# Norms made in the stage ahead, bias in the output copies, class rows combined first, and a Switch loop that turns its tiles two ahead

## The chip, the cores and the metric

The kernel runs on one core of a Trainium2 chip, as one program of 12,174 recorded instructions. The metric is the device time of one execution in microseconds. Before the change the runs shown took 818.83, 821.6 and 843.23 us, median 821.6.

## The reference

A small vision transformer: four images, width 192, 256 tokens and one class row each.

```python
h = tok(x)                                     # three patch levels, fused, 256 tokens an image
h = concat([cls_tok, h])                       # 257 rows an image
h = h + attention(layernorm(h))                # 12 heads, shared extra keys
h = h + soft_moe(layernorm(h))
h = h + hyena(layernorm(h))
h = h + switch_moe(layernorm(h))
# soft_moe, x of 4 x 257 x 192, 32 experts of 32 slots:
xn = x / |x|;  logits = xn @ normalised phi
d_w = softmax(logits, over slots);  c_w = softmax(logits, over all 1024 expert slots)
slots = d_w' @ xn                               # per expert and image
eo = gelu(slots @ w1 + b1) @ w2 + b2            # b2: one row of 192 for each expert
out = c_w @ eo
# switch_moe: top expert of 8 for each row, capacity 256
out = p * (relu(x @ wi[e]) @ wo[e])
```

## The kernel before

The rows lie in `h` as nine tiles of 128 partitions: tiles 0 to 7 hold the tokens, two to an image, and tile `TAIL` = 8 holds the four class rows, one at each of the partitions 0, 32, 64 and 96. The program is a list of stages, and `run` starts one behind the other with all engines meeting in between: tok (0 to 91 us in the trace), attention (91 to 283), the soft layer's dispatch (283 to 368) and its experts with the combination (368 to 559), the hyena inputs (560 to 605), the hyena mix with the routing of the last layer (605 to 702), and the Switch layer (702 to 820). In a stage each engine runs its own list, written by hand, and lists wait for one another through semaphores; nothing reorders them. `keep_busy(k, pe, bank, n)` puts `n` products of a 128 x 128 by a 128 x 512 bf16 tile on PE whose result nobody reads ("fills" from here on, tile `dense` in the trace).

Attention works through twelve chunks, three to an image. `project` forms the output rows of an image after its third chunk, and DVE adds them to `h`. At the end come the class rows (`cls_sums`, `cls_project`). A `Norm` object then makes the layer norm at the head of the next stage: DVE takes the moments of all nine tiles (L103, L106), GpSimd raises to the power -1/2, DVE normalises into `xn` (L111), PE turns `xn` and ScalarE copies it to `xt`. The dispatch does the same with variants of these lines of its own (L1243 to L1251, L1111), and orders its tiles `TAIL`, 0, 1, ... 7; `logits(n)` (L1141) is the product of a turned tile with phi. The class tile's dispatch weights go to DRAM and come back spread by image as `dwc_spread` (L1104).

In the experts' loop two experts of ring R are in work at once, and DVE copies each expert's output from PSUM to `eo` (L1404). The bias b2 enters the combination by a product of its own: for each row the shares of the 32 experts are summed, scaled, turned on PE and copied to `expert_share_t` (L1237), and the combination ends each output with one product of these with b2. The combination is eight token tiles of 8 + 1 products (L1374, L1375), then four class rows of 8 + 1 products each (L1380, L1381, one output row of PSUM for each image), and DVE adds the results to `h`.

The Switch layer: rows are sorted by expert into the DRAM array `sorted_x` by indirect writes of GpSimd (L2079), and 15 tiles of 128 sorted rows are worked off, each with the weights of one expert. SP loads `tile_wi` (L2170) and `route_tile_x` (L2177) into rings of 3. On PE a turn of the loop is

```python
turn_x(*nxt)     # tile i+1: a product with ident (L2210) and two of 64 partitions (L2212)
layer1(*nxt)     # waits for ScalarE's copy of the turned tile (L2279), then 2 x 6 products (L2223, L2227)
layer2(i, r)     # 6 products (L2238)
```

Each of these lines is an fp32 product, which the trace counts as two passes. Results go to DRAM and are gathered at the end (L2202).

## Time and profile before

| | us |
|---|---|
| median of the three runs | 821.6 |
| the profiled execution | 821.6 |
| its span (first to last instruction of the trace) | 819.9 |
| time around the span | 1.7 |
| PE busy | 709.7 (87%) |
| DVE, ACT, POOL busy | 275.2, 221.1, 142.1 |
| mean granted TensorE clock | 0.96 of full speed |

Busy time is what an engine spent in instructions, a share of the span over stages that are bound by different things. Where the views cut a stretch into groups, each line is the start of the group, its busy time, the engine, the line of the program, the operation, output and input tiles with their shapes, and the count; in brackets stands the idle time ahead of it and what ended it.

### The profile page before, as it was taken

The numbers are of one execution on the slowest core, as the hardware profiler recorded it, in microseconds if no ns is written. First come the engines' busy times: TensorE is split into PE (matmuls) and PEld (weight loads), VectorE is DVE, ScalarE is ACT, GpSimd is POOL, SyncE is SP. The second block draws the span as 40 slices with busy tenths as digits, with TensorE's granted clock in tenths as the row PEclk, the third lists the DMA queues.
The fourth block names the chain that finished last, engine by engine and source line by source line (L and its number), as shares of the span: only waits on it lengthen the run. The fifth ranks groups of instructions, "written<-read, shape, count | busy, mean of one in ns | idle before, by whom it ended". The sixth has DMA issues, their size and how long they took to land. (4 is left out here: it accounts for less than half of the span.)

```text
span 819.9 us, 12174 instructions
## 1 busy us (share of the span) xinstructions
PE 709.7 (87%) x4482; PEld 498.9 (61%) x4492; DVE 275.2 (34%) x593; ACT 221.1 (27%) x485; POOL 142.1 (17%) x195
## 2 busy tenths in 40 slices
PE   4069799999999889979999999998979999488995
PEld 3035585454545544439999999873545566277882
DVE  0000325545554369852232323213822252011110
ACT  1033222424333224335444444001410101111111
POOL 6570110100110023320000000000044113100114
PEclk9999899999999999999999999999989997699996
DMA  8208000000000003005888886005338910344412
GB/s 232 70 5 231 2 1 1 1 1 1 1 2 1 0 2 77 1 0 151 242 252 259 252 257 202 1 1 210 96 82 265 358 70 30 120 150 127 141 49 87
DMA packets 29992, 82.54 MB, mean 101 GB/s; under 512 B 7778, under 2 KB 18014, under 8 KB 28738
## 3 DMA queue, kind: packets, MB, share of 16 engines
q1 hardware_dynamic: 26994, 78.18, 31.2%
q0 software_dynamic: 2960, 3.84, 1.8%
q8 instruction: 26, 0.43, 0.2%
q14 instruction: 12, 0.10, 0.0%
HBM read 76.37 MB, written 5.63 MB: 100 GB/s over the span
## 5 line engine op out<-in xcount | busy, mean ns | idle before, releaser
L1344 PE MATMUL banks<-slots,soft_w 96*128 (+1 forms) x768 | 91.0, 275 | 2.4 <-PEq L1097 1.6
L1344 PEld LDWEIGHTS banks<-slots,soft_w 96*128 96x128 f32 x768 | 89.7, 192 | 3.0 <-issue 3.0
L1404 DVE COPY eo<-banks 32x192 f32 x128 | 45.2, 353 | 107.8 <-PE banks L1355 104.8
L1390 ACT ACTIVATE hid<-banks,soft_b 128x128 f32<-128x128 f32 x192 | 55.6, 369 | 62.4 <-PE banks L1344 62.3
L847 DVE TENSOR_REDUCE nm<-banks 128x2 f32<-128x906 f32 x48 | 52.9, 1103 | 44.1 <-PE banks L647 44.1
L1355 PE MATMUL banks<-soft_w,hid 128*128 128x192 f32 x384 | 67.5, 326 | 0.0
L811 ACT ACTIVATE pt<-banks 128x1024 f32<-128x1024 f32 (+1 forms) x48 | 49.1, 1024 | 58.5 <-PE banks L673 58.5
L1355 PEld LDWEIGHTS banks<-soft_w,hid 128*128 128x128 f32 x384 | 61.7, 190 | 0.0
L647 PE MATMUL banks<-kt,qt 32*128 32x453 f32 x192 | 49.4, 590 | 6.1 <-DVE nm L847 3.8
L82 PE MATMUL banks<-dense 128*128 128x512 bf16 x164 | 44.8, 430 | 10.1 <-PEq L2356 7.8
L673 PE MATMUL banks<-qa,kt 32*128 32x256 f32 (+1 forms) x384 | 51.5, 386 | 0.0
L691 PE MATMUL banks<-pt,vt 128*32 128x257 f32 (+2 forms) x384 | 51.0, 386 | 0.4 <-ACT pt L811 0.3
L673 PEld LDWEIGHTS banks<-qa,kt 32*128 32x128 f32 (+1 forms) x384 | 32.4, 172 | 12.9 <-issue 9.0
L82 PEld LDWEIGHTS banks<-dense 128*128 128x128 bf16 x173 | 18.4, 110 | 32.7 <-issue 17.1
L1521 POOL MEMSET hy_u<- 96x16 f32 x1 | 0.1, 114 | 202.3 <-POOLq L2356 202.3
L1141 PE MATMUL banks<-phi,xt 96*128 96x512 f32 x72 | 33.8, 618 | 0.0
L2302 DVE TENSOR_SCALAR tile_ht<-banks 128x384 f32<-128x384 f32 x15 | 8.4, 558 | 73.8 <-PE banks L2227 73.8
L691 PEld LDWEIGHTS banks<-pt,vt 128*32 128x32 f32 (+2 forms) x384 | 18.2, 109 | 24.4 <-issue 8.3
L2238 PE MATMUL banks<-switch_wo,tile_ht 128*128 x180 | 33.0, 334 | 0.0
L2223 PE MATMUL banks<-tile_xt,tile_wi 128*128 128x128 f32 x180 | 25.2, 292 | 8.2 <-ACT tile_xt L2279 7.2
L1118 POOL TENSOR_TENSOR cw<-ex,f 128x1024 f32<-128x1024 f32 x9 | 23.2, 2573 | 46.3 <-ACT f L1213 46.3
L647 PEld LDWEIGHTS banks<-kt,qt 32*128 32x128 f32 x192 | 14.4, 183 | 26.7 <-DVE nm L847 21.2
(280 smaller groups left out, 1019.0 us busy)
## 6 DMA issues: line engine op xcount, KB each, us to landing
soft_w<-in_sw SPq DMA_DIRECT2D x64, 576.0 KB, 5.4
hy_band<-in_hband SPq DMA_DIRECT2D x6, 1540.0 KB, 7.5
tile_wi<-in_wi SPq DMA_DIRECT2D x15, 576.0 KB, 3.7
switch_wo<-in_wo SPq DMA_DIRECT2D x1, 4608.0 KB, 16.2
hy_x_spread<-x_rows SPq DMA_DIRECT2D x24, 128.5 KB, 5.8
vt<-in_vt SPq DMA_DIRECT2D x1, 2496.0 KB
dwc_spread<-dispatch_cls SPq DMA_DIRECT2D x1, 1536.0 KB, 8.5
sorted_x<-route_zeros SPq DMA_DIRECT2D x16, 96.0 KB, 1.8
```

The source lines that it names most:

```text
L82: pe.matmul(k.ps[:, bank, :], k.dense[:, 0:P], k.dense[:, :], start=True, stop=True)
L647: mm = pe.matmul(ps[:, q, 0:NK], qt[row, c, b, j * P:(j + 1) * P], kt[row, c, b, :], start=True, stop=True)
L673: mm = pe.matmul(ps[0:kr, 2 + s % 2 * 2 + q, u * NP_:(u + 1) * NP_], kt[row, c, b, at:at + kr], qa[row, n % 2, :], start=True, stop=True)
L691: mm = pe.matmul(ps[QUAD * g:QUAD * (g + 1), 6, 0:L], vt[0:vr, tile, at:at + VW], pt[0:vr, s % 4, q, u, :], start=t == 0, stop=t == 3)
L811: act.activation(pt[0:kr, s % 4, :, :, 0:NP_], ps[0:kr, at:at + 2, :].rearrange("p g (t q) -> p g t q", t=2), ACT.Exp).then_inc(exped, 1)
L847: dve.tensor_reduce(nm[:, n % 2, j, at:at + QUAD + 1:QUAD], ps[:, 0:2, 0:NK], AXX, ALU.max, negate=True).then_inc(maxed, 1)
L1141: mm = pe.matmul(ps[:, 2 * (n % 2) + c, :], k.xt[:, d, t * P:(t + 1) * P], k.phi[:, d, c * 512:(c + 1) * 512], start=d == 0, stop=d == DC - 1)
L1344: mm = pe.matmul(ps[:, 2 * (r % 2) + j // 3, (j % 3) * P:(j % 3 + 1) * P], k.w1[r][:, d, j * P:(j + 1) * P], rhs, start=d == 0, stop=d == ...
L1355: mm = pe.matmul(ps[:, 4 + r, 0:D], hid[:, r % 2, j, :], k.w2[r][:, j, :], start=j == 0, stop=j == HJ - 1)
L1390: ins = act.activation(hid[:, r % 2, j, :], ps[:, 2 * (r % 2) + j // 3, (j % 3) * P:(j % 3 + 1) * P], ACT.Gelu, bias=k.b1[:, ds(i * R + r, ...
L1404: dve.tensor_copy(eo[SL * r:SL * (r + 1), b, ds(i, 1), :].rearrange("p e d -> p (e d)"), ps[SL * b:SL * (b + 1), 4 + r, 0:D]).then_inc(eo_ ...
L2238: mm = pe.matmul(ps[:, 5 + r, 0:D], hst[:, r, j % 2, j // 2, :], k.wo[:, ds(e, 1), j, :].rearrange("p e n -> p (e n)"), start=j == 0, stop ...
```

## The change

1. **Tok.** The fills at the end of tok fall from 34 to 14.
2. **Norm of the soft layer.** The moments, powers and normalised rows of images 0 to 2 are made during attention (DVE, GpSimd), those of image 3 and of the class rows at the head of the dispatch, as before. The dispatch's order becomes 0, `TAIL`, 1, ... 7, the fills ahead of the first `logits` fall from 14 to 8, and eight tiles rather than five are turned between `logits(0)` and `logits(1)`. At the end of attention, 5 and 4 fills are added beside the class rows.
3. **Bias.** The expert shares, their turns and copies go. SP loads b2 spread over 32 partitions for each place of the ring (four loads), and DVE adds it where it copied before.
4. **Combination.** The four class rows come first, the expert index outside, so that four products to four groups of columns follow one another; then the token tiles, without the bias product, each into a bank of its own.
5. **Norm of the hyena layer.** It is made tile by tile behind each addition, inside the experts' stage; the hyena stage starts with turning rows.
6. **Routing and Switch.** The first loads of `wi` and of the sorted rows are issued in the hyena mix by `route.sync`, ahead of the barrier. ScalarE normalises four tiles of the routing. Fewer fills there, at other places. The turn of the last 64 columns is one PE transpose with 64 partitions of output rather than two products, and ScalarE copies it twice. PE's loop is `layer1(i+1)`, `turn_x(i+2)`, `layer2(i)`; ScalarE's is ReLU of i+1, then the copies of i+2. Before the loop come 3 fills, and 2 fills stand ahead of each of the last gathers' waits.

```diff
-FILL_TOK = 34
+FILL_TOK = 14
...
+                    if n >= HC and n % HC == 1:
+                        done = slice(JT * (n // HC - 1), JT * (n // HC))
+                        pool.wait_ge(next_squares, n // HC)
+                        pool.tensor_tensor(k.rs[:, done], k.vd[:, done], k.half[:, done], ALU.pow
+                                           ).then_inc(next_rstd, 1)
...
+                            keep_busy(k, pe, 0, 5)
                             cls_sums()
...
+                            if n == CHUNKS:
+                                keep_busy(k, pe, 0, 4)
                             project(n // HC - 1)
...
+                        if i == 1 and HC < n < CHUNKS and n % HC == 1:
+                            b = n // HC - 1
+                            done = slice(JT * b, JT * (b + 1))
+                            dve.wait_ge(h_r, b + 1)
+                            for t in range(JT * b, JT * (b + 1)):
+                                dve.bn_stats(k.stats[:, t, :], k.h[:, t, :]).then_inc(next_stats, 1)
+                            for t in range(JT * b, JT * (b + 1)):
+                                dve.wait_ge(next_stats, t + 1)
+                                dve.bn_aggr(k.mv[:, t, :], k.stats[:, t, :]).then_inc(next_moments, 1)
...
+                        if i == 1 and HC < n < CHUNKS and n % HC == 2:
+                            b = n // HC - 1
+                            dve.wait_ge(next_rstd, b + 1)
+                            for t in range(JT * b, JT * (b + 1)):
+                                dve.tensor_scalar(k.xn[:, t, :], k.h[:, t, :], k.mv[:, t, 0:1], k.rs[:, t:t + 1],
+                                                  ALU.subtract, ALU.mult).then_inc(next_normed, 1)
...
-    ORDER = [TAIL, *range(TAIL)]
+    ORDER = [0, TAIL, *range(1, TAIL)]
+    LATE = (TAIL, TAIL - 2, TAIL - 1)
...
-                sp.wait_ge(dw_r, 1)
+                sp.wait_ge(dw_r, 2)
...
-                keep_busy(k, pe, 2, 14)
+                keep_busy(k, pe, 2, 4)
                 pe.wait_ge(k.s_phi_unit, DC)
-                for n in range(4):
-                    turn_x(n)
+                turn_x(0)
+                keep_busy(k, pe, 2, 4)
                 logits(0)
-                for n in range(4, NT):
+                for n in range(1, NT):
                     turn_x(n)
                 logits(1)
...
-                pe.wait_ge(cs_r, NT)
-                for t in range(NT):
-                    mm = pe.transpose(ps[0:EX, t // 4, (t % 4) * P:(t % 4 + 1) * P], fs[:, t, :],
-                                      k.ident[:, :])
-                mm.then_inc(cs_t, 1)
...
-                act.wait_ge(cs_t, 1)
-                for c in range(3):
-                    w = min(512, NT * P - c * 512)
-                    act.activation(cst[:, c * 512:c * 512 + w], ps[0:EX, c, 0:w],
-                                   ACT.Copy).then_inc(cst_r, 1)
...
+                for r in range(R):
+                    sp.dma_start(b2[SL * r:SL * (r + 1), :, :],
+                                 bass.AP(tensor=a["sb2"].tensor, offset=r * D, ap=[[0, SL], [R * D, EC], [1, D]])
+                                 ).then_inc(b2_in, 16)
...
+                for e in range(EC):
+                    for b in range(B):
+                        at = TAIL * P + QUAD * b
+                        mm = pe.matmul(ps[QUAD * b:QUAD * b + 1, TAIL - 1, 0:D], cwt[:, e, at:at + 1], eo[:, b, e, :],
+                                       start=e == 0, stop=e == EC - 1)
+                mm.then_inc(comb_c, 1)
                 for t in range(TAIL):
-                    out = ps[:, t // 2, (t % 2) * D:(t % 2 + 1) * D]
+                    if t == TAIL - 1:
+                        pe.wait_ge(added, B)
+                    out = ps[:, t, 0:D]
                     col = slice(t * P, (t + 1) * P)
                     for e in range(EC):
-                        pe.matmul(out, cwt[:, e, col], eo[:, t // JT, e, :], start=e == 0, stop=False)
-                    pe.matmul(out, cst[:, col], k.b2[:, :], start=False, stop=True).then_inc(comb, 1)
-                for b in range(B):
-                    at = TAIL * P + QUAD * b
-                    out = ps[QUAD * b:QUAD * b + 1, 4, 0:D]
-                    for e in range(EC):
-                        pe.matmul(out, cwt[:, e, at:at + 1], eo[:, b, e, :], start=e == 0, stop=False)
-                    pe.matmul(out, cst[:, at:at + 1], k.b2[:, :], start=False, stop=True).then_inc(comb_c, 1)
+                        mm = pe.matmul(out, cwt[:, e, col], eo[:, t // JT, e, :], start=e == 0, stop=e == EC - 1)
+                    mm.then_inc(comb, 1)
...
+                dve.wait_ge(b2_in, 16 * R)
                 with dve.Fori(0, EC) as i:
                     for r in range(R):
                         dve.wait_ge(l2, i * R + r + 1)
                         for b in range(B):
-                            dve.tensor_copy(
+                            dve.tensor_tensor(
                                 eo[SL * r:SL * (r + 1), b, ds(i, 1), :].rearrange("p e d -> p (e d)"),
-                                ps[SL * b:SL * (b + 1), 4 + r, 0:D]).then_inc(eo_r, 1)
-                for g in range(TAIL // 2):
-                    dve.wait_ge(comb, 2 * g + 2)
-                    hh = k.h[:, 2 * g:2 * g + 2, :].rearrange("p t d -> p (t d)")
-                    dve.tensor_tensor(hh, hh, ps[:, g, 0:2 * D], ALU.add).then_inc(added, 1)
+                                ps[SL * b:SL * (b + 1), 4 + r, 0:D],
+                                b2[SL * r:SL * (r + 1), ds(i, 1), :].rearrange("p e d -> p (e d)"),
+                                ALU.add).then_inc(eo_r, 1)
...
+                dve.wait_ge(comb_c, 1)
                 for b in range(B):
-                    dve.wait_ge(comb_c, b + 1)
                     hh = k.h[QUAD * b:QUAD * b + 1, TAIL, :]
-                    dve.tensor_tensor(hh, hh, ps[QUAD * b:QUAD * b + 1, 4, 0:D],
+                    dve.tensor_tensor(hh, hh, ps[QUAD * b:QUAD * b + 1, TAIL - 1, 0:D],
                                       ALU.add).then_inc(added, 1)
+
+                def moments(n, t):
+                    dve.wait_ge(added, B + n)
+                    dve.bn_stats(k.stats[:, t, :], k.h[:, t, :]).then_inc(next_stats, 1)
+                    dve.wait_ge(next_stats, n + 1)
+                    dve.bn_aggr(k.mv[:, t, :], k.stats[:, t, :]).then_inc(next_moments, 1)
+                    dve.wait_ge(next_moments, n + 1)
+                    dve.tensor_scalar(k.veps[:, t:t + 1], k.mv[:, t, 1:2], LN_EPS, None, ALU.add
+                                      ).then_inc(next_veps, 1)
+
+                def normalize(n, t):
+                    dve.wait_ge(next_rstd, n + 1)
+                    dve.tensor_scalar(k.xn[:, t, :], k.h[:, t, :], k.mv[:, t, 0:1], k.rs[:, t:t + 1],
+                                      ALU.subtract, ALU.mult).then_inc(next_normed, 1)
+
+                moments(0, TAIL)
+                for t in range(TAIL):
+                    normalize(t, TAIL if t == 0 else t - 1)
+                    dve.wait_ge(comb, t + 1)
+                    dve.tensor_tensor(k.h[:, t, :], k.h[:, t, :], ps[:, t, 0:D], ALU.add).then_inc(added, 1)
+                    moments(t + 1, t)
+                normalize(TAIL, TAIL - 1)
...
-                norm.tensor(pe, 7)
+                turn_rows(k, pe, x_turned)
                 keep_busy(k, pe, 7, 4)
                 pe.wait_ge(w_in, 80)
-                pe.wait_ge(norm.xt_ready, NORM_BANKS)
+                pe.wait_ge(xt_ready, NORM_BANKS)
...
-                norm.vector(dve)
...
+                k.route.sync(sp, a)
...
-ROUTE_FILL = 60
+ROUTE_FILL = 58
...
+    def sync(self, sp, a):
+        k = self.k
+        sp.wait_ge(self.te_r, 1)
+        for r in range(RING):
+            self.load_wi(sp, a, 0, r)
+        sp.wait_ge(self.scattered, 16 * NT)
+        for r in range(RING):
+            sp.dma_start(self.xs[r][:, :], k.sorted_x[r * P:(r + 1) * P, :]).then_inc(self.xs_in[r], 16)
...
-        keep_busy(k, pe, 0, 8)
+        keep_busy(k, pe, 0, 6)
...
-        keep_busy(k, pe, 0, 8)
-        for n in range(4, NT):
-            turn_x(n)
-        for n in range(4, NT):
+        keep_busy(k, pe, 0, 4)
+        turn_x(4)
+        turn_x(5)
+        keep_busy(k, pe, 0, 1)
+        turn_x(6)
+        turn_x(7)
+        logits(4)
+        logits(5)
+        turn_x(8)
+        keep_busy(k, pe, 0, 1)
+        for n in range(6, NT):
             logits(n)
-        keep_busy(k, pe, 0, 5)
+        keep_busy(k, pe, 0, 6)
...
+        act.wait_ge(self.nmr_r, 1)
+        for n in range(4):
+            act.activation(k.xn[:, n, :], k.h[:, ORDER_R[n], :], ACT.Identity, bias=self.nmr[:, n:n + 1],
+                           scale=self.rs[:, n:n + 1]).then_inc(self.normed_a, 1)
...
-                    for q in range(2):
-                        mm = pe.matmul(ps[q * DB:(q + 1) * DB, 0, P:2 * P], xs[r][:, DA:D], k.ident[:, :],
-                                       start=True, stop=True)
-                    mm.then_inc(xt_m, 1)
+                    pe.transpose(ps[0:DB, 0, P:2 * P], xs[r][:, DA:D], k.ident[:, :]).then_inc(xt_m, 1)
...
+                keep_busy(k, pe, 7, 3)
                 turn_x(0, 0)
...
+                pe.wait_ge(xt_r, 1)
+                turn_x(0, 1)
                 layer1(0, 0, first=True)
                 with pe.Fori(0, TURNS - 1) as i:
                     for r in range(RING):
-                        nxt = (i + (r + 1) // RING, (r + 1) % RING)
-                        turn_x(*nxt)
-                        layer1(*nxt)
+                        layer1_next(i, r + 1)
+                        turn_x_next(i, r + 2)
                         layer2(i, r)
...
+                    keep_busy(k, pe, 7, 2)
                     pe.wait_ge(gathered[n], 16)
...
+                def copy_xt(i, r):
+                    act.wait_ge(xt_m, i * RING + r + 1)
+                    act.activation(xst[:, r, 0, :], ps[:, 0, 0:P], ACT.Copy)
+                    for q in range(2):
+                        ins = act.activation(xst[q * DB:(q + 1) * DB, r, 1, :], ps[0:DB, 0, P:2 * P], ACT.Copy)
+                    ins.then_inc(xt_r, 1)
+
+                def relu(i, r):
+                    act.wait_ge(h_m, (i * RING + r) * 2 + 1)
                     act.activation(hst[:, r, 0, :, :].rearrange("p j q -> p (j q)"), ps[:, 1, 0:HP * P],
                                    ACT.Relu).then_inc(h_a, 1)
 
...
+                copy_xt(0, 0)
+                copy_xt(0, 1)
+                relu(0, 0)
+                with act.Fori(0, TURNS - 1) as i:
                     for r in range(RING):
-                        tile(i, r)
+                        relu(i + (r + 1) // RING, (r + 1) % RING)
+                        copy_xt(i + (r + 2) // RING, (r + 2) % RING)
```

How the order of the instructions moves on the engines:

DVE at the end of the experts' loop and the start of the hyena stage, before; the branches mark the border of the stages:

```order
L1404 COPY eo<-banks 32x192
L1400 REGISTER_ALU
L1400 COMPARE_AND_BRANCH
L1410 TENSOR_TENSOR h<-h,banks 128x384 x4
L1414 TENSOR_TENSOR h<-h,banks 1x192 x4
L1327 UNCONDITIONAL_BRANCH
L1623 UNCONDITIONAL_BRANCH
L103 BN_STATS stats<-h 128x6 x9
L106 BN_AGGR mv<-stats 128x2 x9
L108 TENSOR_SCALAR veps<-mv 128x9
L111 TENSOR_SCALAR xn<-h,mv,rs 128x192 x9
```

The same place after (the last five rows come once for each token tile):

```order
L1447 TENSOR_TENSOR eo<-banks,b_rows 32x192
L1443 REGISTER_ALU
L1443 COMPARE_AND_BRANCH
L1455 TENSOR_TENSOR h<-h,banks 1x192 x4
L1460 BN_STATS stats<-h 128x6
L1462 BN_AGGR mv<-stats 128x2
L1464 TENSOR_SCALAR veps<-mv 128x1
L1469 TENSOR_SCALAR xn<-h,mv,rs 128x192
L1476 TENSOR_TENSOR h<-h,banks 128x192
```

The copy has become an addition, the class rows are added first, and the norm has moved ahead of the border of the stages.

SP's queue from the hyena mix to the Switch stage, before:

```order
L1687 DMA switch_wo<-in_wo 128x9216
L1675 UNCONDITIONAL_BRANCH
L2166 UNCONDITIONAL_BRANCH
L2169 TENSOR_LOAD route_tile_expert
L2169 ISA x2
L2170 ISA
L2170 DMA tile_wi<-in_wi 128x1152
```

And after:

```order
L1755 DMA switch_wo<-in_wo 128x9216
L2075 TENSOR_LOAD route_tile_expert
L2075 ISA x2
L2076 ISA
L2076 DMA route_tile_wi<-in_wi 128x1152
...
L2085 DMA route_tile_x<-sorted_x 128x192 x3
L1743 UNCONDITIONAL_BRANCH
L2277 UNCONDITIONAL_BRANCH
```

Three loads of weights and three of sorted rows now stand ahead of the border of the stages.

PE in one turn of the Switch loop, before (the last line comes six times):

```order
L2210 MATMUL banks<-ident,route_tile_x 128x128
L2212 MATMUL banks<-ident,route_tile_x 64x128 x2
L2218 REGISTER_ALU
L2223 MATMUL banks<-tile_xt,tile_wi 128x128 x6
L2227 MATMUL banks<-tile_xt,tile_wi 128x128 x6
L2234 ISA
L2234 TENSOR_LOAD route_tile_expert
L2234 ISA x2
L2238 ISA
L2238 MATMUL banks<-switch_wo,tile_ht 128x192
```

And after:

```order
L2321 MATMUL banks<-tile_xt,route_tile_wi 128x128 x6
L2325 MATMUL banks<-tile_xt,route_tile_wi 128x128 x6
L2311 MATMUL banks<-ident,route_tile_x 128x128
L2312 MATMUL banks<-ident,route_tile_x 64x128
L2332 ISA
L2332 TENSOR_LOAD route_tile_expert
L2332 ISA x2
L2336 ISA
L2336 MATMUL banks<-switch_wo,tile_ht 128x192
```

The turn stands behind the first layer now and belongs to the tile after the next.

## Rows read from the trace of the kernel before

**Rows 1.** The page, granted clock in 40 slices of 20.5 us, in tenths.

```profile
PEclk9999899999999999999999999999989997699996
```

**Rows 2.** Timeline of the end of tok: start, busy us, engine, line, what.

```profile
76.35 7.28 PE L82 MATMUL banks<-dense 128*128 128x512 bf16 x33
...
79.03 0.41 ACT L415 ACTIVATE g0b<-g 128x192 f32<-128x192 f32 x1
...
83.47 0.60 PE L276 MATMUL banks<-ident,g0b 128*48 128x128 f32 x4
```

**Rows 3.** Timeline of attention, VectorE.

```profile
162.90 1.10 DVE L847 TENSOR_REDUCE nm<-banks 128x2 f32<-128x906 f32 x1 [1.13 <-PE banks L647]
```

**Rows 4.** Timeline from the end of attention into the dispatch.

```profile
276.80 2.07 PE L712 MATMUL banks<-wp,otc 128*128 128x192 f32 x6 [0.57 <-DVE otc L883]
...
283.30 2.44 DVE L1243 BATCH_NORM_STATS2 stats<-h 128x6 f32<-128x192 f32 x9 [1.04 <-PEq L2356]
...
286.84 1.82 POOL L1111 TENSOR_TENSOR rs<-sum_of_squares,half 128x9 f32<-128x9 f32 x1 [10.12 <-DVE sum_of_squares L1251]
...
290.25 5.29 PE L1141 MATMUL banks<-phi,xt 96*128 96x512 f32 x8
...
322.58 3.60 PE L1141 MATMUL banks<-phi,xt 96*128 96x512 f32 x8
```

**Rows 5.** The tile dwc_spread, 300 to 330 us: its users, its load.

```profile
L1298 DVE SCALAR_TENSOR_TENSOR slots<-dwc_spread,xt,banks x3: 735/736/744, 321.7 to 328.8; 96x512 f32<-96x512 f32 x3
...
L1104 SPq DMA_DIRECT2D dwc_spread<-dispatch_cls x1: 308/308/308, 307.8 to 307.8; - x1
...
DMA to landing us min/median/max: 8.5/8.5/8.5
```

**Rows 6.** Timeline of the end of the dispatch, ScalarE.

```profile
367.24 1.22 ACT L1237 ACTIVATE expert_share_t<-banks 32x512 f32<-32x512 f32 x3 [3.33 <-PE banks L1190]
```

**Rows 7.** The page's costliest groups: busy us, mean ns, idle before, releaser.

```profile
L1404 DVE COPY eo<-banks 32x192 f32 x128 | 45.2, 353 | 107.8 <-PE banks L1355 104.8
```

**Rows 8.** Timelines of the combination, and of a product of attention, PE.

```profile
520.05 2.87 PE L1374 MATMUL banks<-eo,combine_t 128*128 128x192 f32 x16 [1.71 <-DVE eo L1404]
...
546.57 2.76 PE L1380 MATMUL banks<-eo,combine_t 128*1 128x192 f32 x16
...
555.87 2.76 PE L1380 MATMUL banks<-eo,combine_t 128*1 128x192 f32 x16
...
130.55 2.49 PE L740 MATMUL banks<-kt,qc 128*32 128x453 f32 x24
```

**Rows 9.** The loads of L1507 at the start of the hyena stage.

```profile
L1507 SPq DMA_DIRECT2D hy_w_in<-in_hwin x1: 332/332/332, 560.4 to 560.4; - x1
...
L1507 SPq DMA_DIRECT2D hy_pick<-in_hpick x1: 426/426/426, 562.1 to 562.1; - x1
...
DMA to landing us min/median/max: 3.1/3.4/4.9
```

**Rows 10.** Timeline of the hyena inputs, PE.

```profile
569.50 15.23 PE L1542 MATMUL banks<-xt,hy_w_in 96*96 96x512 f32 x48
```

**Rows 11.** Timeline from the routing to the Switch stage.

```profile
698.73 0.96 POOL L2079 DMA_INDIRECT sorted_x<-xn,route_dest_rows  x1 [0.31 <-issue]
...
711.82 0.45 PE L2210 MATMUL banks<-ident,route_tile_x 128*128 128x128 f32 x1 [10.56 <-DMA route_tile_x<-sorted_x]
```

**Rows 12.** The tile sorted_x, 600 to 720 us: from issue to landing.

```profile
DMA to landing us min/median/max: 1.7/1.8/5.6
```

**Rows 13.** Timeline of the Switch loop, one turn from one first layer to the next.

```profile
741.56 1.60 PE L2223 MATMUL banks<-tile_xt,tile_wi 128*128 128x128 f32 x12 [0.48 <-ACT tile_xt L2279]
...
746.22 0.44 PE L2212 MATMUL banks<-ident,route_tile_x 128*64 128x128 f32 x4
...
746.70 0.38 ACT L2279 ACTIVATE tile_xt<-banks 128x256 f32<-128x256 f32 x1 [2.15 <-PE banks L2212]
...
747.14 1.60 PE L2223 MATMUL banks<-tile_xt,tile_wi 128*128 128x128 f32 x12 [0.48 <-ACT tile_xt L2279]
```

179 lines of the change are left out of this document (105 added, 74 removed).

## The prediction

> **What bounds the kernel now.** I read the page first: PE is busy for 87% of the span, and the granted clock is at or near 9 tenths in all but three slices [rows 1]. A mean over stages prices nothing here, because the change touches eight places, each with its own last wait. So I read the timeline of each place and asked there which wait ends last. All sums are made against the profiled execution: span 819.9 us, 1.7 around it, 821.6 in all, which is also the median. No profile-to-median correction is needed. A measurement of this kernel can tell about 2%, 16.4 us, from no change.
>
> The places fall in three kinds, in the program's order [rows 2 to 13]. At the end of tok and the head of the dispatch, the reader is to see PE in fills or behind a chain of small instructions. In the combination PE is busy throughout, with products that the change removes or lays side by side. From the routing to the Switch stage, and then once in each tile of its loop, the bracket on PE's row names a wait, for a load and for a copy.
>
> **Part by part; gains positive.**
>
> *Tok, +3.9.* 33 recorded fills take 7.28 us, 0.22 each, and the transposes that need `g0b` come only behind them, at 83.47 [rows 2]. Fourteen fills end at 76.35 + 3.1 = 79.4. `g0b` is copied by 79.03 + 0.41 = 79.44, so the cover that is gone costs nothing more: transposes at 79.5. Bounds 3.8 and 4.1.
>
> *Attention, -0.5.* A row maximum of DVE waits 1.13 us for PE [rows 3]. Three times, once for each of three images, DVE gets ahead of one of them two moments (2.44 / 9 = 0.27 each [rows 4]), two aggregations and two tiny instructions, some 1.15 us. The idle time just hides that; what is queued behind is the next chunk's maximum, for which PE waits. The normalising pair, as long again as the moments by the elements it reads, fits the next chunk's idle time. GpSimd's power takes 1.82 us for nine columns [rows 4], less for two. Bounds -0.9 and 0. The 5 + 4 fills beside the class rows cost 2.0 us of PE but stand where PE waits; the class projection runs at half clock there, 2.07 us for the six passes recorded, 0.345 each, where the same shape takes 0.18 in the combination [rows 4, 8]. What full clock would return is about what the fills cost: 0, with 0.5 either way.
>
> *Head of the dispatch, +5.4.* The stage starts at 283.3 with moments of nine tiles, power, normalising, turn, and the first logits at 290.25 [rows 4]. Tile 0 now arrives normalised, so eight fills, a turn and a copy are all that is ahead of its logits: 283.3 + 0.9 + 0.2 + 0.4 + fills of 0.9 hidden in part by the copy, about 285.1, so 5.1 earlier. The first logits also took 5.29 where later ones take 3.60 [rows 4]: +1.7 if fills keep the clock. Against it, three more tiles are turned ahead of the second logits (-1.1), and the class tile comes one tile later, so the spread weights, issued at 307.8 and 8.5 us on the way, arrive about when they are first used (321.7 before [rows 5], earlier now): -0.3. The rest of the norm (image 3, class rows) runs under logits. 5.1 + 1.7 - 1.4 = 5.4. Bounds 3.5 (no clock gain) and 6.
>
> *Tail of the dispatch, +1.3.* Three copies of shares, 1.22 us, stand last on ScalarE behind their turns [rows 6]; both go. Bounds 1.2 and 1.5.
>
> *Experts' loop, 0.* DVE adds where it copied, four times for each expert. The copies are 45.2 us of busy time with 107.8 us of idle time ahead of them, nearly all behind PE [rows 7], so an addition at twice the price would still hide. The four b2 loads go ahead of weight loads in SP's queue at the loop's start; the outputs can wait in PSUM for the first of them. If that cover failed, the loop would start some us late; I put 0, inside the range.
>
> *Combination, +11.6.* Eight tiles took (546.57 - 520.05) / 8 = 3.315 each. Without the ninth product, 16 passes remain at 2.80 (0.175 a pass, as in the first row of the group). The four class rows took 12.4 us (four times 555.87 - 546.57 over 3 = 3.10) with one output column active each. Now they follow one another to four column groups. L740, with 32 columns a product, puts 24 passes of 453 columns into 2.49 us, which is about four at once [rows 8]. At that rate the 64 passes take 64 x 0.175 / 4 = 2.8. So 38.9 becomes 8 x 2.80 + 2.8 = 25.2: +13.7. But the norm of the last tile now stands between the last product and the barrier: addition, moments, power, normalising, 2.1 us (power 0.5 to 1.8 of it). Net +11.6; bounds 10.3 and 12.3 with overlap at four.
>
> *Start of the hyena stage, +0.5.* Products began at 569.50, 9.1 us after the first load's issue at 560.4 [rows 9, 10]. The norm is gone, and the loads become last: `hy_pick`, issued at 562.1, lands 4.9 later at most, at 567.0 [rows 9], which leaves 2.5 us of gain. Yet PE, with transposes and four fills alone, idles at the barrier and waits for the loads; the first products then may run at 1.2 GHz as the first logits did (5.29 - 3.60 = 1.7 for one tile [rows 4]): -2. Bounds 0 and 2.5. A sentence beside this: the Trainium skill, "TensorE: Matmul & The Clock Gate", Part 4, says PE transposes do not count as busy for the clock; by it the nine tiles' transposes would not hold the clock, and the term would be the 0.5. No row isolates transposes.
>
> *Routing to Switch, +7.8.* The last scatter is issued at 698.73 + 0.96 = 699.7; the first turn starts at 711.82, after a wait on the load of rows [rows 11]. That load has three loads of weights ahead of it in SP's queue, issued after the barrier; landings of `sorted_x` go from 1.8 (median) to 5.6 us [rows 12]. Issued ahead of the barrier, the chain is 699.7 + 1.8 scatter landing + about 1.9 load landing + issue and semaphores, about 704: +7.8. The prologue has a second turn (-0.5), and the routing head, with ScalarE sharing the normalising and fewer fills, gives 0.5 back, so 7.8 stays. Bounds 5 (the weights still hold up the rows) and 10.
>
> *Switch loop, +10.1.* A turn takes 747.14 - 741.56 = 5.58 us. From the start of the two 64-column products to the next first layer, 746.22 to 747.14, 0.92 us pass, 0.48 of them a wait for ScalarE [rows 13]. With the turn two ahead no wait stands there, and the two products become one transpose of 0.2 at most: 0.72 saved, x 14 = 10.1. What is late next: ScalarE's ReLU and three copies of up to 0.38 follow the first layer's start within about 4.3 us of a 4.86 us turn; it hides, with 0.5 to spare. Bounds 0.52 (7.3) and 0.92 (12.9). Sentences beside this: the Trainium skill, "TensorEngine Tiling (Array Packing)", Restrictions and Gotchas, says column tiling excludes transpose mode for fp32 input. By it the 64-column transpose would run as a two-pass product, 0.1 more a tile, and the sum would lose 1.4. The trace speaks against it: four fp32 transposes with 48 columns each took 0.60, one instruction each [rows 2].
>
> *Last gathers, 0.* Two fills (0.44) beside waits for a gather; 0.5 either way.
>
> Sum: 3.9 - 0.5 + 5.4 + 1.3 + 11.6 + 0.5 + 7.8 + 10.1 = 40.1. 821.6 - 40.1 = **781.5 us**.
>
> **Rivals.**
>
> *A. The class rows do not overlap* (the change does not do what it says there). One output column is not the 32 of L740, and the accumulations lie in one bank. Then 64 passes at 0.175 take 11.2 rather than 2.8: 8.4 less gain, 790. For: the rows before show such products at the price of full ones [rows 8]. Against: those went one image after another, sixteen passes in a row to the same columns, so nothing could overlap.
>
> *B. The clock holds at the two starts.* If fills and turning keep 2.4 GHz at the hyena start and in the routing, where the page shows 6 tenths in a slice [rows 1], the hyena term is 2.5 and the routing gains 3 more: 776.5.
>
> *C. The Switch loop keeps its turn.* If ScalarE's chain or the loads, not the wait removed, set 5.58 us, 10.1 goes: 791.6. Against: ScalarE idles 2.15 us ahead of each copy [rows 13], and rings of three leave each load two turns or more.
>
> *D. Slower than before: the Switch loop at half clock.* Were the loop granted 1.2 GHz, each tile would cost its 4.86 us of PE again, less small waits, 4.8. The gain of 40.1 is eaten at 40.1 / 4.8 = 8.4 tiles; all 15 give 853.5. For: routing runs low just ahead of it [rows 1], and the stage comes up sooner behind it, with three fills. Against: before, the loop began after 10.56 us of idle PE and still shows 9 tenths, and it now has less idle time.
>
> **How the numbers follow.** The forecast with its own bounds has 0.64, A 0.13, B 0.13, C 0.06, D 0.015, and 0.025 is left for A and C together with low ends (800 to 810, some of it inside 2%). All low ends summed give 821.6 - 29.2 = 792.4; all high ones 771.3, and B lies between. A and C end just below 792. The range is 772 to 793, leaving out D and joint failures and the far tails. Faster by over 2% means under 805.2: 0.95. Within 2%: 0.03. Slower by over 2%: 0.02.
>
> **What would show each step.** In the profile after: fills at the end of tok end with `g0b` ready; the first logits of the dispatch start about 2 us behind the stage's start and take 3.6; the class rows of the combination take 2.8 (A: 11), the token tiles 2.8 each; the hyena products start 6.6 us behind its first load; the first turn of Switch starts 4 to 5 us behind the last scatter's issue, not 12; the turn of the Switch loop is 4.86 (C: 5.58), without a wait on ScalarE ahead of the first layer. A granted clock of about 5 tenths in the last slices would be D. The prediction is wrong above all if the two large terms, combination and Switch loop, fail together.

## The result and the profile after

The changed kernel took 780.0 us (median of 12 executions, 773.82 to 794.04) against 822.15 for the kernel before on the same chips (818.13 to 848.23). The ratio is 0.9448, 95% interval 0.9413 to 0.9483: on the profiled 821.6 us that is 776.3 us, a gain of 45.3 where 40.1 were forecast. The predicted time was 781.5, the range 772 to 793.

Both kernels have a quicker and a slower group of executions (before: nine of 818.1 to 826.2 us and three of 839.6 to 848.2; after: seven of 773.8 to 780.5 and five of 790.6 to 794.0), the ratio compares the quicker ones, and the profiled execution of the changed kernel, with a span of 791.9 us, is one of its slower five. Against the profile of before, its tok reaches the second copy of `g0b` 17 us later; what lies behind that is followed below. So the stages are compared here each from its own start.

| stretch, from and to | before | after | gain | forecast |
|---|---|---|---|---|
| tok: second copy of `g0b` done, to its transposes | 4.03 | 0.05 | 4.0 | 3.9 |
| attention: L108 (L110 after) to the dispatch's first moments | 192.25 | 191.80 | 0.4 | -0.5 |
| dispatch: first moments to the first product of the experts | 85.47 | 78.14 | 7.3 | 6.7 |
| experts' loop: to the first product of the combination | 151.28 | 150.21 | 1.1 | 0 |
| combination: to the first instruction of the hyena stage | 40.35 | 27.00 | 13.4 | 11.6 |
| hyena stage: to the last scatter's issue | 138.33 | 138.91 | -0.6 | 1.0 |
| last scatter's issue to the first layer of the first tile | 14.74 | 8.04 | 6.7 | 7.3 |
| Switch loop: to the end of its last second layer | 85.26 | 72.17 | 13.1 | 10.1 |
| gathers: to the end of the span | 21.2 | 21.6 | -0.4 | 0 |

They sum to 45.0; the measured ratio asks for 45.3. That the two agree so closely is in part luck: single rows swing by 1.7 us and more between profiles, as the runs below show. (The forecast's 7.8 for routing to Switch is split as it was worked out: 0.5 for the routing's head ahead of the scatters, 7.3 behind.)

The lines of before on which the table rests, as far as they were not shown ahead of the prediction (timelines: start, busy us, engine, line, what, in brackets the idle time ahead and what ended it):

```profile
91.05 0.17 DVE L108 TENSOR_SCALAR veps<-mv 128x9 f32<-128x9 f32 x1 [1.45 <-PEq L2356]
...
368.77 5.59 PE L1344 MATMUL banks<-slots,soft_w 96*128 96x128 f32 x48 [1.57 <-PEq L1097]
...
522.84 0.59 PE L1375 MATMUL banks<-soft_b,expert_share_t 32*128 32x192 f32 x2
...
560.40 2.44 DVE L103 BATCH_NORM_STATS2 stats<-h 128x6 f32<-128x192 f32 x9 [0.96 <-PEq L2356]
...
592.47 3.91 PE L1542 MATMUL banks<-xt,hy_w_in 96*96 96x512 f32 x12 [0.36 <-ACT hy_x_cls L1616]
...
713.47 2.90 PE L2223 MATMUL banks<-tile_xt,tile_wi 128*128 128x128 f32 x12 [0.57 <-ACT tile_xt L2279]
...
794.56 4.17 PE L2238 MATMUL banks<-switch_wo,tile_ht 128*128 x24
```

And the timeline of the changed kernel, from tok to the hyena products; these lines answer to [rows 2, 4, 7, 8, 10]:

```profile
96.00 0.41 ACT L426 ACTIVATE g0b<-g 128x192 f32<-128x192 f32 x1
96.46 0.62 PE L287 MATMUL banks<-ident,g0b 128*48 128x128 f32 x4 [0.18 <-ACT g0b L426]
...
104.06 0.17 DVE L110 TENSOR_SCALAR veps<-mv 128x9 f32<-128x9 f32 x1 [1.46 <-PEq L2468]
...
290.14 1.24 PE L730 MATMUL banks<-wp,otc 128*128 128x192 f32 x6 [0.54 <-DVE otc L904]
...
295.86 0.88 DVE L1271 BATCH_NORM_STATS2 stats<-h 128x6 f32<-128x192 f32 x3 [1.08 <-PEq L2468]
...
297.81 3.60 PE L1180 MATMUL banks<-phi,xt 96*128 96x512 f32 x8
...
374.00 5.60 PE L1383 MATMUL banks<-slots,soft_w 96*128 96x128 f32 x48 [1.10 <-PEq L1136]
...
524.21 2.78 PE L1412 MATMUL banks<-eo,combine_t 128*1 128x192 f32 x64 [1.76 <-DVE eo L1447]
526.92 21.07 PE L1421 MATMUL banks<-eo,combine_t 128*128 128x192 f32 x128
...
549.83 0.38 DVE L1469 TENSOR_SCALAR xn<-h,mv,rs 128x192 f32<-128x192 f32 x1 [0.65 <-POOL rs L1484]
551.21 2.14 PE L147 MATMUL banks<-ident,xn 128*96 128x128 f32 x18 [3.22 <-PEq L2468]
557.18 18.36 PE L1611 MATMUL banks<-xt,hy_w_in 96*96 96x512 f32 x48 [2.97 <-DMA hy_pick<-in_hpick]
...
583.29 5.60 PE L1611 MATMUL banks<-xt,hy_w_in 96*96 96x512 f32 x12 [0.36 <-ACT hy_x_cls L1685]
```

The reader is to see: the fills end with the copy that the transposes need; the first logits start 1.95 us behind the stage's start and take 3.60, not 6.95 and 5.29; the 64 passes of the class rows take 2.78 us together, where four times 2.76 stood in [rows 8]; the eight token tiles follow in 21.07, 2.6 each. And two places that went the other way: the 48 hyena products take 18.36 us where they took 15.23 [rows 10], and the 12 products of the same line further on take 5.60 where they took 3.91.

The timeline from the last scatter to the end of the Switch loop, with one turn of it in the middle, answers to [rows 11, 13]:

```profile
690.12 0.96 POOL L2173 DMA_INDIRECT sorted_x<-xn,route_dest_rows  x1 [0.30 <-issue]
...
696.24 0.42 PE L2311 MATMUL banks<-ident,route_tile_x 128*128 128x128 f32 x1
...
698.16 2.77 PE L2321 MATMUL banks<-tile_xt,route_tile_wi 128*128 128x128 f32 x12
...
703.29 2.90 PE L2321 MATMUL banks<-tile_xt,route_tile_wi 128*128 128x128 f32 x12 [0.78 <-DVE tile_ht L2414]
...
709.54 1.50 PE L2321 MATMUL banks<-tile_xt,route_tile_wi 128*128 128x128 f32 x12
710.97 0.94 PE L2325 MATMUL banks<-tile_xt,route_tile_wi 64*128 64x128 f32 x12
711.84 0.33 PE L2311 MATMUL banks<-ident,route_tile_x 128*128 128x128 f32 x1
712.00 0.27 PE L2312 MATMUL banks<-ident,route_tile_x 128*64 128x128 f32 x1
712.11 2.12 PE L2336 MATMUL banks<-switch_wo,tile_ht 128*128 x12
714.06 1.50 PE L2321 MATMUL banks<-tile_xt,route_tile_wi 128*128 128x128 f32 x12
...
766.16 4.17 PE L2336 MATMUL banks<-switch_wo,tile_ht 128*128 x24
```

No bracket stands on PE in this turn any more. A turn is 714.06 - 709.54 = 4.52 us, it was 5.58. The first layer of the first tile runs at half clock (2.77 against 1.50), as it did before (2.90); that of the second tile does too (2.90), which before it did not (1.58).

### The profile page after: what moved, and what is told of

Read it like the earlier page. It is cut to its first block and busy times, and to the rows that moved or that the text cites. A ratio compares the mean times of both kernels' runs of the same rounds, so it can differ in the third digit from the quotient of the medians.

```text
span 791.9 us, 12026 instructions
## 1 busy us (share of the span) xinstructions
PE 680.2 (86%) x4388; PEld 487.8 (62%) x4398; DVE 279.8 (35%) x608; ACT 223.2 (28%) x507; POOL 146.3 (18%) x206
## 5 line engine op out<-in xcount | busy, mean ns | idle before, releaser
L1447 DVE TENSOR_TENSOR eo<-banks,b_rows 32x192 f32 x128 | 45.3, 354 | 105.2 <-PE banks L1394 102.2
L84 PE MATMUL banks<-dense 128*128 128x512 bf16 x148 | 43.0, 433 | 11.8 <-PEq L2468 10.3
L1484 POOL TENSOR_TENSOR rs<-veps,half 128x1 f32<-128x1 f32 x9 | 4.9, 542 | 180.1 <-DVE veps L1464 180.1
L84 PEld LDWEIGHTS banks<-dense 128*128 128x128 bf16 x157 | 16.5, 109 | 29.6 <-issue 18.5
L1180 PE MATMUL banks<-phi,xt 96*128 96x512 f32 x72 | 32.1, 592 | 0.0
L1156 POOL TENSOR_TENSOR cw<-ex,f 128x1024 f32<-128x1024 f32 x9 | 23.2, 2574 | 43.3 <-ACT f L1247 43.3
L665 PEld LDWEIGHTS banks<-kt,qt 32*128 32x128 f32 x192 | 14.4, 183 | 26.7 <-DVE nm L868 21.2
L1611 PE MATMUL banks<-xt,hy_w_in 96*96 96x512 f32 (+1 forms) x72 | 27.8, 543 | 3.3 <-DMA hy_pick<-in_hpick 3.0
```

The costliest lines, as they stand in the source:

```text
L84: pe.matmul(k.ps[:, bank, :], k.dense[:, 0:P], k.dense[:, :], start=True, stop=True)
L665: mm = pe.matmul(ps[:, q, 0:NK], qt[row, c, b, j * P:(j + 1) * P], kt[row, c, b, :], start=True, stop=True)
L1180: mm = pe.matmul(ps[:, 2 * (n % 2) + c, :], k.xt[:, d, t * P:(t + 1) * P], k.phi[:, d, c * 512:(c + 1) * 512], start=d == 0, stop=d == DC - 1)
L1447: dve.tensor_tensor(eo[SL * r:SL * (r + 1), b, ds(i, 1), :].rearrange("p e d -> p (e d)"), ps[SL * b:SL * (b + 1), 4 + r, 0:D], b2[SL * r: ...
```

## The experiments

Ten kernels were run, all made from the changed one. Where a total says little because of the delay in tok, the price is read from the stage.

**The changed kernel again.**

> The changed kernel itself once more, as the base of the runs beside it. Both theories expect about 776 us. The first profile of the changed kernel had ScalarE waiting 22 us in tok for something remote, which the profile of before had not; theory 1 (this wait comes and goes with the execution) expects the same kernel to run now without it, with the turned tiles of tok about 17 us earlier, and every stage behind tok within 0.5 us of the first profile. Theory 2 (the change itself brings the wait) expects it again.

It took 789.1 to 799.1 us, median 793.5, ratio 0.9661: not the 776 that both theories expected. The wait for something remote was there again (19.3 us), so it is no accident of one execution; but kernels below that keep the whole change run without it, so theory 2 falls too. What it goes with is followed further down. The stages behind tok agreed within 0.5 us only in part: the dispatch took 79.6 (78.14 in the first profile), and from the first hyena product to the last scatter 136.8 us passed (132.9). These two swing from execution to execution by more than some terms of the sum. In the dispatch the place can be read: 65 us behind the stage's start PE has waited 3.2 us for GpSimd, and the 24 products that follow take 9.4 us here and 8.0 in the first profile.

**Class rows one image after another.**

```diff
-                for e in range(EC):
-                    for b in range(B):
+                for b in range(B):
+                    for e in range(EC):
                         at = TAIL * P + QUAD * b
```

> One part undone: the class rows of the combination are formed one image after another, eight expert groups each, still ahead of the token tiles and without the bias product. Theory 1 (neighbouring products to different column groups overlap, four at a time): the 64 passes go from 2.8 back to about 11, and as they now stand ahead of the token tiles all of it shows: about 8 us more than the changed kernel. Theory 2 (one output column is cheap by itself, or the gain was the ninth product and the place): the passes stay under 4 us, no more than 1 us in the total.

Timeline of that kernel, PE:

```profile
525.08 8.62 PE L1412 MATMUL banks<-eo,combine_t 128*1 128x192 f32 x64 [1.76 <-DVE eo L1447]
533.63 21.07 PE L1421 MATMUL banks<-eo,combine_t 128*128 128x192 f32 x128
```

That is 8.62 against 2.78 us with the same 64 passes: 5.8 us come from the order of two loops alone. Theory 1 holds: in the changed kernel the first four passes start within 0.02 us of one another, the next four 0.16 later. Its 11 us were too much. Passes to the same column follow one another every 0.16 us here as well, but the first four passes of the next image start while the last four of the one before are at work, so that only 12 of 16 show for each of the first three images. The four executions took 778.9 to 800.9 us, the changed kernel beside it 789.1 to 799.1, which is too wide to show 5.8.

**Tile turned one ahead.** PE's loop is turn of i+1, first layer of i+1, second layer of i again, and ScalarE copies ahead of its ReLU.

```diff
-                        layer1_next(i, r + 1)
-                        turn_x_next(i, r + 2)
+                        turn_x_next(i, r + 1)
+                        layer1_next(i, r + 1)
                         layer2(i, r)
...
```

> One part undone: in the Switch loop the tile is turned one ahead, straight ahead of its first layer, as before the change; the single transpose of the last 64 columns and ScalarE's three copies stay. Theory 1 (the gain of the loop is the wait for ScalarE's copy): the wait comes back in each of 14 turns, longer than the 0.48 us it was, since three copies stand in it now, some 0.8 to 1.0; with the two transposes in the open the turn goes from 4.53 to about 5.6, and the total is 13 to 16 us longer. Theory 2 (the gain is the one product less): the turn stays under 4.9, the total within 5 us.

Timeline of that kernel, PE, one turn of the loop:

```profile
743.11 0.27 PE L2311 MATMUL banks<-ident,route_tile_x 128*128 128x128 f32 x1
743.21 0.27 PE L2312 MATMUL banks<-ident,route_tile_x 128*64 128x128 f32 x1
744.29 1.60 PE L2321 MATMUL banks<-tile_xt,route_tile_wi 128*128 128x128 f32 x12 [0.80 <-ACT tile_xt L2382]
...
746.69 2.22 PE L2336 MATMUL banks<-switch_wo,tile_ht 128*128 x12
748.75 0.27 PE L2311 MATMUL banks<-ident,route_tile_x 128*128 128x128 f32 x1
```

The turn is 748.75 - 743.11 = 5.64 us against 4.52, and from the last scatter's issue to the end of the loop 95.5 us pass, 15.3 more than in the changed kernel (the median was 807.7, 14.2 more than the changed kernel beside it). Theory 1 holds: without the look-ahead nothing of the loop's gain is left. The single transpose is short (in the changed kernel its successor starts 0.11 us behind it), but with the tile turned one ahead PE waits 0.80 us for ScalarE's three copies where it waited 0.48 for one, which takes back what the transpose saves: 5.64 is no better than the 5.58 of before.

**First loads behind the barrier.**

```diff
-                k.route.sync(sp, a)
...
+                k.route.sync(sp, a)
```

The line goes from the end of SP's list in the hyena mix to the head of its list in the Switch stage.

> One part undone: the first loads of weights and sorted rows are issued in the Switch stage, behind the barrier, as before the change. Theory 1 (the rows were late because their loads stood behind the barrier and behind three loads of weights): the first layer of the first tile starts 13 to 15 us behind the last scatter's issue rather than 8, and the total is 5 to 7 us longer. Theory 2 (the earlier start came from the routing's own head and the order of ScalarE's work): the first layer stays within 10 us of the last scatter's issue, the total within 2 us.

Timeline, GpSimd and PE:

```profile
693.30 0.96 POOL L2172 DMA_INDIRECT sorted_x<-xn,route_dest_rows  x1 [0.30 <-issue]
...
706.16 0.47 PE L2311 MATMUL banks<-ident,route_tile_x 128*128 128x128 f32 x1 [8.23 <-DMA route_tile_x<-sorted_x]
...
708.13 1.28 PE L2321 MATMUL banks<-tile_xt,route_tile_wi 128*128 128x128 f32 x5
```

(The last row is cut off where the view's window ends; its start is what counts.) 14.83 us from the last scatter's issue to the first layer, 8.04 with the loads ahead: theory 1, 6.8 us. The median was 799.4, 5.9 more than the changed kernel beside it.

**GpSimd's gathers in tok wait for ScalarE.**

```diff
                 phi.rnorms(pool)
+                pool.wait_ge(yr2, 1)
                 for j in range(G_TOK):
```

> Added to the changed kernel, nothing else changed: in tok GpSimd waits for ScalarE's copy y2t before it issues its second batch of 16 gathers. In the profiles of the changed kernel ScalarE copies y2t at about 63 us, 18 us after PE had its input ready, and 4.6 us after the last gather was issued; in the profile of before GpSimd happened to pause 7 us between its batches (it waited for ScalarE's sums of phi), and ScalarE copied y2t at 45.9. Theory 1 (ScalarE is held up while GpSimd issues gathers, and gets through in a pause): y2t at 42 to 47 us, the last gather is issued about 5 to 8 us later than 58.5, which nothing waits for before 79 us, and all runs lie at 774 to 780. Theory 2 (ScalarE is late for a reason of its own, as the memory or the time of the start): y2t comes no earlier, gathers are later by 20 us, and runs lie at 790 or above.

All six executions lay at 776.8 to 781.5, ratio 0.9474 (0.9445 to 0.9504), and y2t came at 45.97, as theory 1 has it. In the profile, though, ScalarE's sums of phi had come late anyway (40.95), as before the change, so a pause would have been there without the wait. The test proper is in the kernel with everything at once, below, where they came early. The second copy of `g0b` started at 82.27, against 79.49 in the profile with the routing fills, which has y2t in time without any wait; so this wait is no cure without a price.

**Fills around the start of the hyena stage.**

```diff
+                pe.wait_ge(added, B + 1)
+                keep_busy(k, pe, 0, 10)
...
-                keep_busy(k, pe, 7, 4)
+                keep_busy(k, pe, 7, 15)
```

The first two lines stand behind the last product of the combination, the others behind the turned rows of the hyena stage.

> Added to the changed kernel: 10 fills on PE behind the last product of the combination, while VectorE normalises, and 15 rather than 4 behind the turned rows of the hyena stage, while the loads are on the way. In the changed kernel PE idles 3.2 us at the barrier and 3 us at the loads, and the 48 products that follow take 18.4 us where they took 15.2 before. Theory 1 (the idle time at the barrier and at the loads lowers the granted clock for the products): turning takes 2.1, the 48 products 15.2, and the total is 3 us shorter. Theory 2 (the clock falls anyway, by what PE did earlier): the fills run at half clock, take 6.4 us rather than 3.2 and delay the products by up to 3 us; the total is the same or up to 3 us longer.

Timeline, PE:

```profile
550.49 2.10 PE L84 MATMUL banks<-dense 128*128 128x512 bf16 x9
553.66 2.14 PE L147 MATMUL banks<-ident,xn 128*96 128x128 f32 x18 [1.07 <-PEq L2470]
555.64 3.40 PE L84 MATMUL banks<-dense 128*128 128x512 bf16 x15
560.21 15.26 PE L1613 MATMUL banks<-xt,hy_w_in 96*96 96x512 f32 x48 [1.17 <-DMA hy_pick<-in_hpick]
```

15.26 us for the 48 products, 3.1 less, and from the end of the combination to the end of these products 25.0 us rather than 27.5: theory 1, as far as the clock goes. Three executions took 771.7 to 774.1, two 793.9 and 795.9; the ratio of 0.9403 (0.9362 to 0.9445) overlaps that of the changed kernel, so the 3 us are not shown in the total. One thing limits them. In six of the nine profiles without these fills the low clock falls on the turning instead (3.63 us for it with the class rows by image, 4.05 with the routing fills below), the products then take 15.26 too, and the turning's delay is hidden behind the loads: with the routing fills the same stretch takes 24.7 us. So the fills are worth 2.5 us against the first profile of the changed kernel and nothing against those six.

**More fills behind the routing.**

```diff
-ROUTE_FILL = 58
+ROUTE_FILL = 76
```

> One number changed: 76 rather than 58 fills behind the routing, so that PE is busy until about the barrier ahead of the Switch stage, where it idles 4.6 us now. In the changed kernel the first layers of the first two tiles run at half clock, 2.8 and 1.6, then 2.9 and 1.3 us rather than 1.5 and 0.9 each. Theory 1 (the idle time ahead of the stage lowers the clock): both tiles take 2.4 us each, the total is 3 to 4 us shorter. Theory 2 (the two levels come from the turning and the waits inside the stage): the first layers stay at 2.8, no change in the total; if the fills end behind the other engines at the barrier, up to 1 us longer.

Timeline, PE (the last scatter's issue stands at 669.91):

```profile
675.19 0.81 PE L84 MATMUL banks<-dense 128*128 128x512 bf16 x3 [1.11 <-PEq L2468]
...
677.29 1.50 PE L2321 MATMUL banks<-tile_xt,route_tile_wi 128*128 128x128 f32 x12
...
680.44 1.58 PE L2321 MATMUL banks<-tile_xt,route_tile_wi 128*128 128x128 f32 x12 [0.78 <-DVE tile_ht L2414]
```

Both first tiles run at full clock, and from the last scatter to the end of the loop 75.9 us pass, 4.3 less than in the changed kernel. Four executions: 768.9 to 771.0, ratio 0.9376 (0.9344 to 0.9407), the interval below that of the changed kernel. Theory 1.

**No fills ahead of the first logits.**

```diff
-                keep_busy(k, pe, 2, 4)
                 pe.wait_ge(k.s_phi_unit, DC)
                 turn_x(0)
-                keep_busy(k, pe, 2, 4)
                 logits(0)
```

> One part taken away: the eight fills ahead of the first logits of the dispatch. The changed kernel's first logits take 3.60 us and start 1.95 us behind the start of the stage. Theory 1 (the prediction's: the fills keep the clock): the logits start 1.0 to 1.4 us earlier in the stage but take about 5.3, so the total is the same to 1 us longer. Theory 2 (the stage is short enough now, and the fills at the end of attention keep the clock): the logits take 3.6, start 1.4 us earlier, and the total is 1 to 1.5 us shorter.

Timeline of that kernel, the head of the dispatch:

```profile
295.98 0.88 DVE L1269 BATCH_NORM_STATS2 stats<-h 128x6 f32<-128x192 f32 x3 [1.08 <-PEq L2466]
...
296.84 3.70 PE L1180 MATMUL banks<-phi,xt 96*128 96x512 f32 x8 [0.47 <-ACT xt L1231]
```

The logits start 0.86 us behind the stage's start rather than 1.95 and take 3.70: the eight fills are not what holds the clock, and cost about 1 us. The dispatch takes 78.85 us, against 79.8 in profiles that are as slow near the stage's end. Theory 2, from the stage: the ratio of 0.9468 (0.9425 to 0.9511) can't tell so little from nothing.

**All at once.** Gathers behind x2t, the hyena and routing fills, no fills ahead of the logits.

> The changed kernel with what the runs so far point to: GpSimd waits in tok for ScalarE's copies x2t (not y2t, which ended 2.8 us late at the second g0b) before its second batch of gathers; 10 fills behind the combination and 15 in the hyena stage; 76 fills behind the routing; no fills ahead of the first logits of the dispatch. Theory 1 (each of these sits at its own last wait, so the gains add): tok as in the quick executions, 3 us less at the hyena products, 4.3 less from the last scatter to the end of the Switch loop, 0.9 less in the dispatch, that is 765 to 770 in all runs. Theory 2 (what one place gives, the granted clock takes back at the next): no better than 769 to 771, as the routing fills alone.

768.0 to 773.8 in five executions and 802.5 in one; ratio 0.9373 (0.9335 to 0.9412). That is no better than the routing fills alone: theory 2 by the time. In the profile the places keep what they gave, and against the profile with the routing fills alone 1.1 us are won in tok and 1.0 in the dispatch; the hyena fills win nothing there, because without them that profile had the low clock on the turning, and the rest of the hyena stage, from these products to the last scatter, takes 1.6 us longer though no edit touches it. Timeline of ScalarE and GpSimd in its tok:

```profile
29.19 0.18 ACT L1047 ACTIVATE phi_ss<-banks 128x8 f32<-128x8 f32 x1 [17.98 <-remote]
...
40.44 0.59 ACT L389 ACTIVATE x2t<-banks 48x512 f32<-48x512 f32 x1 [2.94 <-remote]
41.32 1.08 POOL L279 DMA_INDIRECT g<-in_x,idx  x1 [2.83 <-ACT x2t L389]
...
44.92 0.31 ACT L393 ACTIVATE y2t<-banks,tb 64x64 f32<-64x64 f32 x1 [3.89 <-PE banks L314]
```

And of the changed kernel, where nothing holds the second batch back:

```profile
29.14 0.18 ACT L1046 ACTIVATE phi_ss<-banks 128x8 f32<-128x8 f32 x1 [18.30 <-remote]
...
38.67 1.08 POOL L278 DMA_INDIRECT g<-in_x,idx  x1 [0.19 <-issue]
...
40.40 0.59 ACT L388 ACTIVATE x2t<-banks 48x512 f32<-48x512 f32 x1 [3.65 <-remote]
63.12 0.31 ACT L392 ACTIVATE y2t<-banks,tb 64x64 f32<-64x64 f32 x1 [22.12 <-remote]
```

The two agree until x2t. Where the second batch waits for x2t, y2t follows PE at once; where it starts ahead of x2t, y2t comes 18 us later, behind the end of the batch.

**No fills at the end of attention either.** Taken out are the 5 and 4 fills beside the class rows and the 8 ahead of the logits, with the gathers behind x2t.

> Taken away from the changed kernel: the 5 and 4 fills at the end of attention and the 8 ahead of the first logits of the dispatch; GpSimd waits in tok for ScalarE's copies x2t, so that tok is the same in all runs. Without the last 8 alone the first logits took 3.70 us, not 5.3. Theory 1 (the fills at the end of attention keep the clock up for the dispatch): without them the class projection goes from 1.24 to about 2.1 us and the first logits to about 5.3; the dispatch starts 1 us earlier and its first logits end 1 to 2 us later than with the fills: 776 to 779. Theory 2 (the clock was low before because of the 7 us from the end of attention to the first logits, and these are gone): logits stay at 3.6 to 3.8, and the total is 773 to 775.

Timeline of that kernel, PE, the end of attention and the head of the dispatch:

```profile
271.75 1.24 PE L731 MATMUL banks<-wp,otc 128*128 128x192 f32 x6 [0.57 <-DVE otc L902]
...
277.48 7.05 PE L1178 MATMUL banks<-phi,xt 96*128 96x512 f32 x8 [0.47 <-ACT xt L1229]
```

First logits of 7.05 us, half clock throughout, where every profile with these fills has 3.60 or 3.70: it is the fills at the end of attention that hold the clock for the dispatch. They do nothing for the class projection, which takes 1.24 us with and without them, so that half of theory 1 fell. They cost 1.0 us of attention (191.2 against 190.1, beside the combined kernel) and spare 1.6 in the dispatch (78.9 against 80.5), though the logits alone lose 3.35: near the stage's end this profile has full clock where the combined kernel's has not. Three executions took 775.0 to 777.0 us and one 788.3, ratio 0.943 (0.9388 to 0.9473), which lies between the two theories and does not decide.

## Why the prediction was right, and where it was not

The total was right, and most of its mechanisms are shown; the terms are off by up to 3.0 us (Switch loop). Most were put too low; the hyena row, the row behind the last scatter and the gathers were put too high. Three terms were tested by undoing their part alone (the order of the class rows, the first loads, the look-ahead of the Switch loop); tok, the norms and the bias are read from the timelines.

- **Tok** came as worked out, 4.0 for 3.9. What was not foreseen is the delay ahead of it: the forecast took tok's way to the first `g0b` as fixed.
- **Attention** was put at a loss of 0.5 and gained 0.4, above its bounds of -0.9 and 0 and just inside the 0.5 that was allowed for the fills on top. The class projection and the product behind it ran at full clock, the first in 1.24 us rather than 2.07, the second in 2.11 rather than 3.01. The forecast had this as a return on the fills, but the projection stays at 1.24 without them. Why it was at half clock before is open.
- **Dispatch, head and tail**: 7.3 for 6.7 in the first profile and in the one with class rows by image (78.14 us both), 5.6 to 5.9 in six others (79.6 to 79.8), by the swing near the stage's end. The logits start and last as forecast. The step that failed is the reason given for their clock: "+1.7 if fills keep the clock" was said of the eight fills at the stage's head, and the runs show that the nine at the end of attention do it (3.70 us without the eight, 7.05 without the nine as well).
- **Experts' loop**: the additions hide, as forecast (DVE's mean is 354 ns, it was 353). The gain of 1.1 is mostly one wait on weights of 0.9 us in the trace of before, which the forecast had not priced. It is absent in the profiles of the changed kernels; whether the change removes it is open.
- **Combination**: the mechanism is shown (2.78 us forecast as 2.8; rival A fell, and its true price is 5.8 and not 8.4). The token tiles were mis-sized: 2.80 each, where 21.07 / 8 = 2.63 was measured. The 2.80 is no reading of the row that the forecast names (2.87 for 16 passes); it is the way from the first of the 16 to the ninth product, 522.84 - 520.05 = 2.79, and the change from one kind of product to the other that this way holds goes with the ninth product. With it 1.4 us of the 1.8 missing are found; the last tile's norm, 1.9 us rather than 2.1, gives 0.2 more.
- **Start of the hyena stage**: the products start 6.0 us behind the stage's start, forecast 6.6, and lose 3.1 to the clock, forecast 2. Rival B was right about what the clock is worth at this place, and in six of nine profiles without the hyena fills the 48 products did run at full clock; in the profiled execution they did not. At the Switch stage 4 us came, but only with the 18 added fills. The row's -0.6 has a piece that the forecast did not name: the 12 products of the same line further on run at half clock (5.60 us, 3.91 before), in ten of the eleven profiles of changed kernels. The sentence on the Trainium skill, "TensorE: Matmul & The Clock Gate", Part 4, that transposes do not count as busy for the clock, is not settled here: with 10 fills ahead of the transposes and 15 behind them the clock held, and in the profile with the routing fills it was low on the transposes (4.05 us) and full on the products behind them and four fills. The second leans against it, but no run has the transposes alone.
- **Routing to Switch**: 7.7 for 7.8, by the mechanism named: 6.7 behind the last scatter's issue (undone, 6.8 come back), and 1.0 in the routing's head (from the first addition to `h` to the last scatter's issue, 33.78 to 32.74), which lies in the table's row above and of which 0.5 were forecast.
- **Switch loop**: the wait that was named is the one that went (undone, 15 us come back; rival C fell). The term was mis-sized: 0.72 us a turn was forecast, 1.06 measured. Fourteen turns make 14.8, of which the second tile at half clock takes back 1.7, and 13.1 remain. The forecast let the first transpose stand at its 0.2 us and took 0.2 for the second. In the trace both together hold PE for 0.27 us, and the products on both sides pack closer where nothing is waited for: 1.43 for 1.53 us to the second half of the first layer, 1.95 for 2.06 in the second layer. From the sentence on the Trainium skill, "TensorEngine Tiling (Array Packing)", Restrictions and Gotchas (column tiling excludes transpose mode for fp32 input), the forecast had drawn a second pass, beside its sum: the transpose with 64 columns is one record and 0.11 us to its successor, so no second pass is seen. Whether such a transpose is column tiling at all, no run shows.
- **Slower, rival D**: half clock held for the first tile and most of the second (before: for the first), far from the 8.4 tiles of its turning point.

## What to carry to other kernels

Look in a loop for an engine that waits for a neighbour's copy of its own last result, and move the producing instruction one turn further ahead; price it by the period from start to start, since the instructions around the removed wait packed closer too. Let products to single rows of output go to different column groups one behind the other: the order of two loops was worth 5.8 us here. And after a stage has been shortened, look again at the granted clock of what starts it: cheap fills over an idle stretch ahead of dense work gave 4 us here, and fills at a place that did not need them cost 1.
